# Attention with expert layers on one core: stack loads, maxima, normalisation and half swap moved to other engines

### What does this kernel compute?

```python
x = x + _layernorm(attn(_layernorm(x)))       # x: 2048 x 512
q, k, v = x @ w_q.T, x @ w_k.T, x @ w_v.T     # 16 heads, D = 32
q, k = rope(q), rope(k)                       # x * cos + swap_halves(x) * sin
scores = where(block_causal_mask, (q @ k.T) / sqrt(32), -inf)
ctx = softmax(scores) @ v
...
x = x + _layernorm(moe(_layernorm(x)))        # 32 experts, 4 per token, and a shared one
```

### What does the change do?

Four things change. The halves are swapped by two ScalarE copies out of PSUM in place of two transfers. In the attention the sync engine issues all stack loads: at the start those of the first group, queries and keys of each chunk in turn, and those of the second group only as each block of the first ends. ScalarE, not VectorE, copies the transposed maxima and issues their transfers, and the transposes stand after the fourth score matmul of a step, not after the second. The normalisation on VectorE is dealt out in three parts over the next step. The wait for the ones moves from the start of TensorE's stream to their first use, and the loads of the first stacks are spread over eight slots of the projection.

```diff
@@ project, sync engine
-            def swap_halves(slot):
-                r = slot % RING
-                sp.wait_ge(raw_copied, slot + 1)
-                if slot >= RING:
-                    sp.wait_ge(sin_done, slot - RING + 1)
-                for to in (0, HALF):
-                    sp.dma_start(rot[to:to + HALF, r], raw[HALF - to:P - to, r]).then_inc(rot_in[r], 16)
...
-                if slot == N // 2:
-                    load_first()
+                if 0 <= slot - N // 2 < 8:
+                    load_first(slot - N // 2)
@@ project, ScalarE, copy_raw
                     act.wait_ge(cos_done, slot - RING + 1)
-                    act.wait_ge(rot_in[slot % RING], 2 * uses(slot))
+                    act.wait_ge(roped_done, slot - RING + 1)
+                for to in (0, HALF):
+                    act.copy(rot[to:to + HALF, slot % RING], qk[HALF - to:P - to, slot % BANKS])\
+                        .then_inc(halves_swapped, 1)
                 act.copy(raw[:, slot % RING], qk[:, slot % BANKS]).then_inc(raw_copied, 1)
@@ attention_order
             order.append(("scores", s, j))
-            if j == 1:
+            if j == HG - 1:
                 order.extend(("turn", t) for t in turn_now)
+            if parts:
+                order.append(parts.pop(0))
...
             if steps[s - 1][0] != b:
-                order.append(("normalise", steps[s - 1][0]))
+                order.append(("weighed", steps[s - 1][0]))
+                parts = [("normalise", steps[s - 1][0], part) for part in range(3)]
@@ attention, sync engine
             for c in range(1, NQ):
                 load_stack(sp, 0, 0, c)
                 load_rows(sp, qst[c], rows_dram, 0, c, q_in[c])
-            for c in range(NQ):
-                load_rows(sp, kst[1][c], rows_dram, 1, c, k_in[1][c])
+                load_stack(sp, 1, 0, c)
+                load_rows(sp, kst[0][c], rows_dram, 1, c, k_in[0][c])
             for b, (g, qc) in enumerate(blocks):
-                sp.wait_ge(max_rows_set, b + 1)
-                for j in range(HG):
-                    sp.dma_start(qst[qc][MAX_ROW:MAX_ROW + 2, j].bitcast(F32),
-                                 max_rows[j * D:j * D + 2, :].bitcast(F32)).then_inc(max_rows_in, 16)
-                if b >= 2:
-                    store_ctx(sp, b - 2)
+                sp.wait_ge(pv_done, first_step[b] + steps_in[b])
+                if g + 1 < NG:
+                    load_stack(sp, 0, g + 1, qc)
+                if g == 0:
+                    load_rows(sp, kst[1][qc], rows_dram, 1, qc, k_in[1][qc])
+                    load_stack(sp, 1, 1, qc)
+                if qc == NQ - 1 and g + 2 < NG:
+                    for c in range(NQ):
+                        load_stack(sp, 1, g + 2, c)
                 store_ctx(sp, b)
@@ attention, TensorE
+                    if s == 0:
+                        pe.wait_ge(ones_set, 1)
...
-            pe.wait_ge(ones_set, 1)
@@ attention, ScalarE
-            for c in range(1, NQ):
-                load_stack(act, 1, 0, c)
-                load_rows(act, kst[0][c], rows_dram, 1, c, k_in[0][c])
-            for c in range(NQ):
-                load_stack(act, 1, 1, c)
...
+            def max_to_rows(b):
+                g, qc = blocks[b]
+                act.wait_ge(turned, b + 1)
+                if b:
+                    act.wait_ge(max_rows_in, 64 * b)
+                act.copy(max_rows[:], ring[bank_of["turn", b]][:]).then_inc(max_rows_set, 1)
+                act.wait_ge(max_rows_set, b + 1)
+                for j in range(HG):
+                    act.dma_start(qst[qc][MAX_ROW:MAX_ROW + 2, j].bitcast(F32),
+                                  max_rows[j * D:j * D + 2, :].bitcast(F32)).then_inc(max_rows_in, 16)
```

More of the change, by code:

```diff
@@ L121, with load_heads @@
 M_ROWS, S_ROWS = MAX_ROW, MAX_ROW + 2
-def load_heads(eng, to, heads_dram, s, g, c, ready):
-    for r, part in enumerate(((0, 0, 1), (0, 1, 0))[s]):
+def load_heads(eng, to, heads_dram, s, g, c, ready, rows=(0, 1, 2)):
+    for r in rows:
+        part = ((0, 0, 1), (0, 1, 0))[s][r]
         eng.dma_start(to[r * D:(r + 1) * D].bitcast(F32),
@@ L171, in project @@
         projected, raw_copied = signals.sem("a_projected"), signals.sem("a_raw_copied")
-        rot_in = [signals.sem(f"a_rot_in{r}") for r in range(RING)]
+        halves_swapped = signals.sem("a_halves_swapped")
         cos_done, sin_done, roped_done = signals.sem("a_cos_done"), signals.sem("a_sin_done"), signals.sem("a_roped_done")
@@ L218, in load_tables, with load_first @@
                     sp.dma_start(table[:, c % 2], dram[:, c * QC:(c + 1) * QC]).then_inc(tables_in[c % 2], 16)
[L220 to L228, removed]
+            def load_first(n):
+                s, r = divmod(n, 4)
+                if n == 0:
+                    for ring in (0, NG % RING):
+                        sp.wait_ge(heads_out[ring], 32 * len(range(ring, NG + 1, RING)))
+                    sp.wait_ge(rows_out, 16)
+                if r < 3:
+                    load_heads(sp, (first_q, first_k)[s], heads_dram, s, 0, 0, first_in, (r,))
+                else:
+                    load_rows(sp, (first_q, first_k)[s], rows_dram, s, 0, first_in)
             sp.dma_start(ident[:], identity_dram).then_inc(ident_in, 16)
@@ L244, in _ @@
                     load_x((c + 2) * NB + u - NB)
-                if slot < N:
-                    swap_halves(slot)
                 if slot >= 2:
@@ L420, in rope @@
                     dve.wait_ge(tables_in[c % 2], 32 * (c // 2 + 1))
-                dve.wait_ge(rot_in[r], 32 * (slot // RING + 1))
+                dve.wait_ge(halves_swapped, 2 * (slot + 1))
                 dve.tensor_tensor(rot[:, r], rot[:, r], sin[:, c % 2], ALU.mult).then_inc(sin_done, 1)
@@ L473, in attention_order @@
     order, n, spent = [], 0, 0
-    waiting = []
+    waiting, parts = [], []
     def unit():
@@ L506, in attention_order @@
             if steps[s - 1][0] != b:
-                order.append(("normalise", steps[s - 1][0]))
+                order.append(("weighed", steps[s - 1][0]))
+                parts = [("normalise", steps[s - 1][0], part) for part in range(3)]
     order.append(("values", len(steps) - 1))
-    order.append(("normalise", blocks - 1))
+    order.append(("weighed", blocks - 1))
+    order.extend(("normalise", blocks - 1, part) for part in range(3))
     assert n == len(units) and not waiting
@@ L533, in attention @@
     assert all(len(a) != 1 for a in added)
-    bank_of, use_of, uses = {}, {}, {"exp": 0, "max": 0}
+    bank_of, use_of, uses = {}, {}, {"exp": 0, "max": 0, "turn": 0}
     taken_by = [None] * RING
@@ L540, in attention @@
         if what in ("scores", "max", "turn"):
-            key, by = (what, *at), "exp" if what == "scores" else "max"
+            key, by = (what, *at), {"scores": "exp"}.get(what, what)
             bank = len(bank_of) % RING
@@ L572, in attention @@
         negmax_done, negmax_split = signals.sem("b_negmax_done"), signals.sem("b_negmax_split")
+        turned = signals.sem("b_turned")
         max_rows_set, max_rows_in = signals.sem("b_max_rows_set"), signals.sem("b_max_rows_in")
@@ L617, in _ @@
                 load_rows(sp, qst[c], rows_dram, 0, c, q_in[c])
-            for c in range(NQ):
-                load_rows(sp, kst[1][c], rows_dram, 1, c, k_in[1][c])
+                load_stack(sp, 1, 0, c)
+                load_rows(sp, kst[0][c], rows_dram, 1, c, k_in[0][c])
             for b, (g, qc) in enumerate(blocks):
-                sp.wait_ge(max_rows_set, b + 1)
-                for j in range(HG):
-                    sp.dma_start(qst[qc][MAX_ROW:MAX_ROW + 2, j].bitcast(F32),
-                                 max_rows[j * D:j * D + 2, :].bitcast(F32)).then_inc(max_rows_in, 16)
-                if b >= 2:
-                    store_ctx(sp, b - 2)
-            for b in range(len(blocks) - 2, len(blocks)):
+                sp.wait_ge(pv_done, first_step[b] + steps_in[b])
[7 more added lines that the diff above has]
+                        load_stack(sp, 1, g + 2, c)
                 store_ctx(sp, b)
@@ L654, in bank_free @@
                     by, use = freed_before[key]
-                    pe.wait_ge(exp_done if by == "exp" else max_done, use)
+                    pe.wait_ge({"exp": exp_done, "max": max_done, "turn": max_rows_set}[by], use)
                 return ring[bank_of[key]]
@@ L674, in turn_max @@
                     last = pe.transpose(out[:, t * P:(t + 1) * P], spread[:, t], ident[:])
-                last.then_inc(max_ready, 1)
+                last.then_inc(turned, 1)
             def scores(s, j):
@@ L749, in _ @@
                     exps(*at)
[L750 to L758, removed]
+                elif what == "weighed":
+                    copy_pv(*at)
+                elif what == "turn":
+                    max_to_rows(*at)
         @block.vector
@@ L783, in negate_and_split @@
                 if b:
-                    dve.wait_ge(max_ready, use_of["turn", b - 1])
```

(24 more changed lines are left out.)

### What does the profiler show before the change?

One profiled execution on the slowest core, in us unless ns is written; L12 is line 12 of the kernel. 1 busy time (PEld: TensorE's weight loads), 2 busy tenths in 40 slices (PEclk: granted clock), 3 DMA queues, 4 the chain that ended last, 5 costly groups with the idle time before them and its releaser, 6 DMA issues. The chain is left out here.

```text
span 1917.0 us, 27193 instructions
## 1 busy us (share of the span) xinstructions
PE 1600.5 (83%) x9010; PEld 1176.0 (61%) x9010; DVE 1136.6 (59%) x2044; ACT 785.5 (41%) x1549; POOL 901.4 (47%) x620
## 2 busy tenths in 40 slices
PE   7987489979879899868659999999799999999400
PEld 5766244445445445325548888888699999999400
DVE  7766498667667777037565554555655454555366
ACT  3322145545446556714411222121466666666211
POOL 2322025826627647825423221110567676766475
PEclk9988699889889999977679999999999999999755
DMA  6766810040040100043111010120577767676365
GB/s 206 228 182 190 159 34 26 10 111 23 24 104 24 29 28 2 12 136 118 53 49 34 17 32 18 19 59 12 181 243 231 258 225 248 229 241 207 98 197 170
DMA packets 130830, 213.98 MB, mean 112 GB/s; under 512 B 14200, under 2 KB 66680, under 8 KB 130744
## 3 DMA queue, kind: packets, MB, share of 16 engines
q1 hardware_dynamic: 97925, 135.46, 23.4%
q10 hardware_dynamic: 20547, 44.03, 8.2%
q0 software_dynamic: 12288, 33.60, 5.5%
HBM read 157.93 MB, written 46.74 MB: 107 GB/s over the span
## 5 line engine op out<-in xcount | busy, mean ns | idle before, releaser
L770 DVE TENSOR_REDUCE tops<-ring 128x1 f32<-128x512 f32 (+3 forms) x640 | 348.2, 604 | 155.7 <-PE ring L667 153.3
L737 ACT ACTIVATE probs<-ring 128x512 f32<-128x512 f32 (+3 forms) x640 | 303.2, 536 | 320.8 <-PE ring L683 293.2
L647 POOL TENSOR_TENSOR sums<-sums,probs 128x2048 f32<-128x2048 f32 x60 | 274.5, 4575 | 31.5 <-ACT probs L737 25.5
L667 PE MATMUL ring<-k_stack,q_stack 112*128 112x512 f32 (+2 forms) x480 | 176.0, 388 | 12.2 <-DVE tops L770 8.8
L683 PE MATMUL ring<-q_stack,k_stack 114*128 114x512 f32 (+1 forms) x480 | 181.9, 399 | 3.8 <-DVE tops L770 3.6
L647 POOL TENSOR_TENSOR sums<-probs 128x2048 f32<-128x2048 f32 x12 | 54.9, 4575 | 273.4 <-ACT probs L737 273.4
L1292 POOL DMA_INDIRECT ids_scratch<-s_token,s_slot x64 | 65.6, 1025 | 211.0 <-DMA ids_scratch<-s_token,s_slot 204.5
L683 PEld LDWEIGHTS ring<-q_stack,k_stack 114*128 114x128 f32 x480 | 90.7, 194 | 113.6 <-ACT probs L737 46.0
L694 PE MATMUL pv<-probs,v 128*32 128x512 f32 (+3 forms) x1280 | 156.7, 562 | 2.8 <-ACT probs L737 2.8
L1546 PE MATMUL e_gu<-e_xgT,e_wg 128*128 128x256 f32 (+1 forms) x1152 | 152.1, 281 | 6.0 <-POOL e_wu L1511 6.0
L1546 PE MATMUL e_gu<-e_xgT,e_wu 128*128 128x256 f32 (+1 forms) x1152 | 150.8, 280 | 0.0
(11 more groups left out here) (187 smaller groups left out, 2851.5 us busy)
## 6 DMA issues: line engine op xcount, KB each, us to landing
e_wg_raw<-in_w_gate SPq DMA_DIRECT2D x32, 704.0 KB, 4.4
e_wu_raw<-in_w_up SPq DMA_DIRECT2D x32, 704.0 KB, 5.7
y_scratch<-e_y ACTq DMA_DIRECT2D x32, 512.0 KB, 6.4
e_wd_raw<-in_w_down SPq DMA_DIRECT2D x31, 512.0 KB, 4.6
k_stack<-k_scratch ACTq DMA_DIRECT2D x42, 256.0 KB
a_rot<-a_raw SPq DMA_DIRECT2D x64, 128.0 KB, 2.8
q_scratch<-a_hilo SPq DMA_DIRECT2D x32, 256.0 KB, 2.7
k_scratch<-a_hilo SPq DMA_DIRECT2D x32, 256.0 KB, 2.4
```

Source lines behind the costliest of these rows:

```text
L647: pool.tensor_tensor(sums[:], so_far, probs[s % PROBS][:], ALU.add).then_inc(summed, 1)
L667: pe.matmul(out[:, 0:w], qst[qc][0:M_ROWS, j, qt % QT * P:(qt % QT + 1) * P], kst[g % 2][kc][0:M_ROWS, j, 0:w], start=True, stop=True).the ...
L737: act.activation(probs[s % PROBS][:, j, q0:QC], ring[bank_of["scores", s, j]][:, q0:QC], ACT.Exp, scale=scale).then_inc(exp_done, 1)
L770: dve.tensor_reduce(tops[:, blocks[b][0] % 2, qt, j, kc:kc + 1], ring[bank_of["max", n]][:, 0:w], AX.X, ALU.max).then_inc(max_done, 1)
```

### How long did it take before?

| what | before |
|---|---|
| median of 3 runs (lowest to highest) | 1916.9 us (1909.63 to 1918.97) |
| the profiled execution, its own time | 1918.82 us |
| span in the profile | 1917.0 us |
| mean granted clock of TensorE | 0.905 |
| TensorE matmul (PE) busy | 1600.5 us (83%) |
| VectorE (DVE) busy | 1136.6 us (59%) |
| ScalarE (ACT) busy | 785.5 us (41%) |
| GpSimd (POOL) busy | 901.4 us (47%) |

### Faster or slower?

New time over old: 0.9944, so faster.

The kernel after the change takes 1901.85 us, the median of five runs (1900.86 to 1906.29), against 1912.8 us in five runs of the kernel before (1909.63 to 1918.97). The ratio is 0.9944, with a 95% interval from 0.9919 to 0.9970. The change gained 11 us, where 41 were forecast.

What follows compares the result with a forecast made beforehand. The prediction took TensorE to set the pace where the change acts. Its gains, 18 + 3 + 8 + 4 + 8 = 41 us, would bring 1916.9 to 1876 us, with a range from 1850 to 1900.

Steps and rivals of the forecast that it cites:

- five gains: Whole kernel: 18 us first-score wait, 3 us ones, 8 us maxima transposes, 4 us warmer clock, 8 us projection; 41 us.
- slow case: ScalarE's in-order half copies delay high parts and raw copies, maxima still wait: about 1935 us; slower by over 0.5%: 0.04.
- The first scores' wait for the maxima's transfer: Attention start: first score matmul stands 21.3 us for the maxima's transfer into the first query stack; 18 us counted.
- the wait for the ones: TensorE's 9.6 us wait goes, but the next head's query and key loads end the same stretch; 3 us counted.
- In the projection: VectorE idles 32.7 us for swapped halves, TensorE's transposes 12.0 us behind it; 8 us of that counted.
- The transposes of the maxima: Attention: they wait 17.7 us in six pieces for VectorE; two score products later this halves, 8 us.
- The granted clock between 200 and 250 us: TensorE's clock there is 0.75; a warmer one may give 4 us.
- The half copies: Projection: two more ScalarE copies in each of 32 slots, 37 us in all, hidden because its slot load stays below TensorE's.
- TensorE sets the pace: Where the change acts, mostly the attention: TensorE busy over nine tenths of most stretches, so time it regains reaches the end.

### Why was the prediction wrong?

The forecast was 1876 us and the measured time 1901.85 us. The main cause is shown: the normalisation's last product, with both inputs in SBUF, was dealt to a later place and there runs beside GpSimd's addition of exponentials. It takes 50.4 us over the 16 blocks instead of 11.1, and stops VectorE's maxima, which TensorE needs to go on. With the product reading its first input from PSUM, at the same place, the products took 10.8 us and the kernel 1865.75 us. With the three parts put back into one piece it took 1878.23 us. With the normalisation dealt out in three parts and nothing else changed, the kernel before became 25 us slower, 1941.16 against 1916.12 us.

**The step that failed** is the sum: it counted five gains, 41 us in all, and had no term for the normalisation in three parts, though the diff showed them. Where the sum had nothing, the runs showed a loss of 38.6 us in the attention. The forecast's slow case sought the danger in ScalarE's order of work, not in VectorE.

**The other steps came out near their sizes**, one of them partly by luck. The first scores' wait for the maxima's transfer was to shrink by 18 us; it went from 21.3 to 4.2, by 17.1. The change gave this transfer another queue and took 3 MB of key loads out of the start; the runs don't tell the two apart. Without the wait for the ones, 3 us were counted; the waits between the first maxima and the next loads went from 16.1 us (9.6 and 6.5) to 14.4 (6.9 and 7.5), by 1.7. In the projection 8 us were counted, out of TensorE's 12.0 us wait behind the swapped halves; its last value matmul starts at 165.0 us instead of 174.0, by 9.0. But that wait gave only 3.6 us (12.0 to 8.4). A wait of the value matmuls for ScalarE's copies gave 2.7 us (2.7 to none), and the projection's matmuls were busy 3.7 us less, with the granted clock between 100 and 150 us at 1.00 instead of 0.90. The size was right, the reason only in part. The three gains (17.1, 1.7 and 9.0) make 27.8 us against 29, and 27.8 is just what the first score matmul moved. The transposes of the maxima were to wait 8 us less; they wait 10.3 us instead of 17.7, now for VectorE's row maxima. The granted clock between 200 and 250 us rose from 0.75 to 0.88 of full speed, as was expected of a shorter wait; the 4 us given to it were not measured by themselves.

**The half copies**, 37 us more work for ScalarE, were rightly taken as hidden. ScalarE's busy time between 40 and 180 us rose from 46.1 to 78.6 us, and the projection still ended 9.0 us earlier. VectorE waits longer for ScalarE's high parts (25.3 us instead of 11.4), but no longer 32.7 us for the swapped halves.

**The balance.** Without the long products the attention would take 560.4 us and not 581.6, as the kernel whose product reads PSUM shows, which even pays 19.5 us of new waits. So the rest of the change is worth about 27.8 + 21.2 = 49 us, an estimate from these traces, and the products took back 38.6 of them: 10.4 us remain, against 11 measured. The forecast's 41 us lies near the 49 partly by luck, because a gain was missing from the sum too. In the kernel before, ScalarE twice issued 15 stack loads in a row, from 393 and from 546 us, and TensorE stood 8.2 and 8.9 us for the exponentials behind them. After the change the sync engine issues these loads. TensorE's wait for the exponentials in the kernel before, 210 to 800 us:

```profile
PE ring L683 <- ACT probs L737: 17.8, 5, 8.9
```

The same after the change:

```profile
PE ring L685 <- ACT probs L734: 3.6, 3, 1.6
```

That is 14.2 us which the forecast did not count.

**TensorE sets the pace** was too simple. It is busy for some nine tenths of the attention (532.5 of 599.0 us after the change), but it takes its PSUM banks back from VectorE in a fixed order. Six banks don't bridge a stop of over 4 us: behind a product of 4.34 us TensorE stood 3.30 us. So a product that stops VectorE stops TensorE, even though VectorE idles over 120 us there in all.

**It could have been read from the kernel before.** Its timeline between 299 and 318 us:

```profile
299.20 18.71 POOL L647 TENSOR_TENSOR sums<-sums,probs 128x2048 f32<-128x2048 f32 x4 [0.65 <-ACT probs L737]
...
314.26 3.68 DVE L781 CAST negmax_hi<-negmax 128x16 fp32r<-128x16 f32 x1
...
317.98 0.18 DVE L785 COPY negmax_spread<-negmax_hi 128x16 f32<-128x16 f32 x1
```

A cast of 16 elements in each partition takes 3.68 us and ends at 317.94, when GpSimd's run of additions ends (299.20 + 18.71 = 317.91). The same cast takes 0.17 us elsewhere. A row whose mean is nearly eight times its least value (1350 against 174 ns), beside a GpSimd that adds for 4.6 us at a time, told that VectorE's place in time sets its price. The cast has one input, not two, so two inputs in SBUF are not the only case in which VectorE is held up; no run here tries what decides it for the cast.

### What carries over to other kernels?

When a change moves a VectorE instruction, look at what GpSimd does at the new place, not only at how long the instruction took at the old one. If both its inputs lie in SBUF and GpSimd's work reads SBUF, let it read one from PSUM where that is possible: in this kernel that turned 50.4 us of products into 10.8 and brought 36 us, with 19.5 us of new waits already paid. And compare least, median and largest duration of a group: one instruction with 0.67 and 4.92 us in the same kernel is waiting, though the profile calls it busy.

### What did the runs show of the hardware?

The stop is counted as busy time. In the kernel after VectorE's 16 products show 50.4 us busy and 0.1 us idle before them; none of VectorE's waits names GpSimd, and the loss shows one step later, as TensorE's wait for `tops`.

An addition that begins first is not slowed. The ten additions inside which a long product began took 4.50 to 4.54 us, against 4.58 us in the mean of the kernel before. In one block of the kernel after the two began together, and there the addition was the longer one, 5.12 us, and the product took 0.67:

```profile
264.37 5.12 POOL L649 TENSOR_TENSOR sums<-probs 128x2048 f32<-128x2048 f32 x1 [18.12 <-ACT probs L734]
264.39 0.67 DVE L811 TENSOR_TENSOR ctx<-pv_raw,rden 128x512 f32<-128x512 f32 x1
```

Something like it shows in the projection, weaker, where GpSimd multiplies by the cosines: VectorE's product with the sines takes 0.68 us in the median and up to 1.78 us, and its mean rose from 917 to 1042 ns. TensorE's transposes there did not wait longer for it (16.8 us in all, 20.0 before). No run takes GpSimd away there.
